# Query parts stored once and told apart in the loads

**Profiler page.** One profiled execution on the slowest core, in us unless ns is written; L12 is line 12 of the kernel. 1 busy time (PEld: TensorE's weight loads), 2 busy tenths in 40 slices (PEclk: granted clock), 3 DMA queues, 4 the chain that ended last, 5 costly groups with the idle time before them and its releaser, 6 DMA issues. The chain is left out here.

```text
span 1738.2 us, 40830 instructions
## 1 busy us (share of the span) xinstructions
PE 1411.3 (81%) x12204; PEld 752.3 (43%) x12205; DVE 1137.8 (65%) x2703; ACT 865.1 (50%) x1382; POOL 655.8 (38%) x1060
## 2 busy tenths in 40 slices
PE   4569999999995658887386899999999954788871
PEld 2223333333332638776332333333333334677771
DVE  7668888888873862222285888888888658422223
ACT  2317777777773023332243377777777820333323
POOL 3302222222321137777443122222222232477774
PEclk9759999999997559999755699999999975699996
DMA  5952221122113201111368122221222141011115
GB/s 162 303 187 61 68 73 60 61 73 66 60 46 102 75 11 46 45 45 44 88 208 291 34 75 61 66 73 60 63 71 65 46 120 37 21 47 45 45 45 160
DMA packets 146064, 143.88 MB, mean 83 GB/s; under 512 B 21136, under 2 KB 130896, under 8 KB 145744
## 3 DMA queue, kind: packets, MB, share of 16 engines
q1 hardware_dynamic: 135952, 123.89, 23.3%
q0 software_dynamic: 9216, 18.89, 3.9%
q10 hardware_dynamic: 832, 0.33, 0.1%
HBM read 71.47 MB, written 70.78 MB: 82 GB/s over the span
## 5 line engine op out<-in xcount | busy, mean ns | idle before, releaser
L932 DVE TENSOR_REDUCE ab_ways<-ab_ring 128x1 f32<-128x512 f32 (+2 forms) x576 | 363.8, 685 | 50.9 <-PE ab_ring L823 30.0
L932 DVE TENSOR_REDUCE aa_ways<-aa_ring 128x1 f32<-128x512 f32 (+2 forms) x576 | 363.8, 685 | 50.8 <-PE aa_ring L823 30.0
L761 ACT ACTIVATE aa_prob<-aa_st 128x1024 f32<-128x1024 f32 (+3 forms) x384 | 296.0, 809 | 91.2 <-PE aa_st L852 85.8
L761 ACT ACTIVATE ab_prob<-ab_st 128x1024 f32<-128x1024 f32 (+3 forms) x384 | 296.0, 809 | 90.0 <-PE ab_st L852 84.4
L725 POOL TENSOR_SCALAR_AFFINE_SELECT ab_prob<-ab_prob 128x512 f32<-128x512 f32 x128 | 81.2, 634 | 297.8 <-ACT ab_prob L761 297.8
L725 POOL TENSOR_SCALAR_AFFINE_SELECT aa_prob<-aa_prob 128x512 f32<-128x512 f32 x128 | 81.2, 634 | 297.8 <-ACT aa_prob L761 297.8
L870 PE MATMUL ab_pv<-ab_prob,v 128*32 128x512 f32 (+3 forms) x1536 | 164.3, 500 | 1.4 <-POOL ab_prob L725 1.0
L870 PE MATMUL aa_pv<-aa_prob,v 128*32 128x512 f32 (+3 forms) x1536 | 164.3, 500 | 1.4 <-POOL aa_prob L725 1.0
L848 PE MATMUL aa_st<-qL,kL 48*128 48x512 bf16 (+3 forms) x768 | 131.1, 331 | 1.6 <-ACT aa_prob L761 1.1
L848 PE MATMUL ab_st<-qL,kL 48*128 48x512 bf16 (+3 forms) x768 | 131.1, 331 | 1.6 <-ACT ab_prob L761 1.1
L852 PE MATMUL aa_st<-qS,kS 48*128 48x512 bf16 (+3 forms) x768 | 130.8, 326 | 0.0
(11 more groups left out here) (318 smaller groups left out, 2464.9 us busy)
## 6 DMA issues: line engine op xcount, KB each, us to landing
qL<-qL_parts SPq DMA_DIRECT2D x128, 96.0 KB
kL<-kL_parts SPq DMA_DIRECT2D x128, 96.0 KB
attention_rows<-aa_oT SPq DMA_DIRECT2D x32, 256.0 KB, 2.0
attention_rows<-ab_oT SPq DMA_DIRECT2D x32, 256.0 KB, 2.0
qS<-qS_parts SPq DMA_DIRECT2D x128, 48.0 KB
kS<-kS_parts SPq DMA_DIRECT2D x128, 48.0 KB
w<-in_w SPq DMA_DIRECT2D x2, 2048.0 KB, 12.9
xnT<-attention_rows SPq DMA_DIRECT2D x8, 512.0 KB, 6.2
```

Source lines behind the costliest of these rows:

```text
L761: nc.scalar.activation(prob[u % PBUF][:, ROWG * x:ROWG * (x + 1), 0:n], st[bank][:, :, 0:n], ACT.Exp, scale=SCALE).then_inc(st_free, 1)
L932: nc.vector.tensor_reduce(dst, src, AX.X, ALU.max).then_inc(ring_free, 1)
```

**Old kernel.**

| | before |
|---|---|
| median of three runs | 1740.41 us |
| profiled execution, its time | 1740.07 us |
| its span | 1738.2 us |
| TensorE (PE) busy | 1411.3 us, 81% |
| VectorE (DVE) busy | 1137.8 us, 65% |
| ScalarE (ACT) busy | 865.1 us, 50% |
| GpSimd (POOL) busy | 655.8 us, 38% |
| moved by all queues | 143.88 MB in 146064 packets |
| loads of parts (qL, kL, qS, kS) | 4 x 128 transfers, 96 KB (L) and 48 KB (S) |

**Task.**

```python
B, S, H, HD = 4, 1024, 16, 8
q, k, v = split_heads(proj_q(x)), split_heads(proj_k(x)), split_heads(proj_v(x))   # B, H, S, HD
scores = jnp.einsum('bhqd,bhkd->bhqk', q, k) / jnp.sqrt(jnp.float32(HD))
scores = jnp.where(jnp.tril(jnp.ones((S, S), dtype=bool)), scores, -jnp.inf)
attn = jax.nn.softmax(scores, axis=-1)
ctx = jnp.einsum('bhqk,bhkd->bhqd', attn, v).transpose(0, 2, 1, 3).reshape(B, S, 128)
x = x + proj_o(ctx)
```

**Modification.** Query parts are stored once each, three rows for a feature, with one transfer a chunk in place of five. The copies that the products need are made in the loads: for each product, each of the two heads side by side has a load of its own that writes every n-th partition. Keys are stored per product as before, and their loads have the same bytes as before. A half of a group has 22 loads (4 of keys, 18 of queries) in place of 8. The bytes of the loads are unchanged; a chunk's stores go from 18 to 12 part rows for a feature.

```diff
--- before.py
+++ after.py
@@ -321,21 +321,31 @@
 
 
 
+
 SLOT_OF = (lambda part: part, lambda part: PARTS - 1 - part)
-PLACES = [[places(products, side, SLOT_OF[side]) for products in (LARGE, SMALL)] for side in range(2)]
-STORES = [sum(len(runs) for runs in PLACES[side]) for side in range(2)]
-NL = 8 * 16
+PLACES = [places(products, 1, SLOT_OF[1]) for products in (LARGE, SMALL)]
+STORES = [1, sum(len(runs) for runs in PLACES)]
+NL = ROWG * (2 + len(LARGE) + len(SMALL)) * 16
 
 
 def load_group(nc, sp, k, loaded, g, par, half):
 
-    for large, q, kk, n in ((True, "qL", "kL", LROWS), (False, "qS", "kS", SROWS)):
+
+    cols = slice(half * CH, (half + 1) * CH)
+    for products, q, kk in ((LARGE, "qL", "kL"), (SMALL, "qS", "kS")):
+        n = len(products)
         for r in range(ROWG):
-            rows = slice(64 * r, 64 * r + n)
-            cols = slice(half * CH, (half + 1) * CH)
-            for dst, dram in ((k[q][par][rows, half, :, :], k[q + "_dram"]), (k[kk][par][rows, :, cols], k[kk + "_dram"])):
-                sp.dma_start(dst, bass.AP(dram.tensor, (g * HG + r) * n * S + half * CH,
-                                          [[S, n], [ROWG * n * S, SLOTS], [1, CH]])).then_inc(loaded[half][par], 16)
+            first, end = 64 * r, 64 * r + n * HD
+            dram = k[kk + "_dram"]
+            sp.dma_start(k[kk][par][first:end, :, cols],
+                         bass.AP(dram.tensor, (g * HG + r) * HD * n * S + half * CH,
+                                 [[S, n * HD], [ROWG * HD * n * S, SLOTS], [1, CH]])).then_inc(loaded[half][par], 16)
+            dram = k["q_dram"]
+            for row, (part, _) in enumerate(products):
+                sp.dma_start(k[q][par][first + row:end:n, half, :, :],
+                             bass.AP(dram.tensor, ((g * HG + r) * HD * PARTS + part) * S + half * CH,
+                                     [[PARTS * S, HD], [ROWG * HD * PARTS * S, SLOTS], [1, CH]])
+                             ).then_inc(loaded[half][par], 16)
 
 
 def project(nc, tag, x, xn, xnT, ident, x_in, results, v_sb, k, loaded, wq, wk,
@@ -512,12 +522,13 @@
                     adder.load(sp, c + adder.buffers)
                 seq, half = divmod(c, S // CH)
                 cols = slice(half * CH, (half + 1) * CH)
-                for s, names in enumerate((("qL", "qS"), ("kL", "kS"))):
-                    sp.wait_ge(third_done, 2 * c + s + 1)
-                    for name, runs in zip(names, PLACES[s]):
-                        for row, slot, n in runs:
-                            sp.dma_start(k[name + "_dram"][seq, :, row:row + n, cols],
-                                         parts[(2 * c + s) % 4][:, slot:slot + n, :]).then_inc(stored[s][c % 2], 16)
+                sp.wait_ge(third_done, 2 * c + 1)
+                sp.dma_start(k["q_dram"][seq, :, :, cols], parts[2 * c % 4][:]).then_inc(stored[0][c % 2], 16)
+                sp.wait_ge(third_done, 2 * c + 2)
+                for name, runs in zip(("kL", "kS"), PLACES):
+                    for row, slot, n in runs:
+                        sp.dma_start(k[name + "_dram"][seq, :, row:row + n, cols],
+                                     parts[(2 * c + 1) % 4][:, slot:slot + n, :]).then_inc(stored[1][c % 2], 16)
             for s in range(2):
                 for i in range(2):
                     sp.wait_ge(stored[s][i], 16 * STORES[s] * (N // 2))
@@ -1485,8 +1496,8 @@
         b_bq, b_bk, b_bkd = sb("b_bq", [P, 1]), sb("b_bk", [P, 1]), sb("b_bkd", [64, 1])
         b_bv, b_bo = sb("b_bv", [P, D]), sb("b_bo", [P, D])
 
-        large = {n: nc.dram_tensor(f"{n}_parts", (B, D, len(LARGE), S), BF16).ap() for n in ("qL", "kL")}
-        small = {n: nc.dram_tensor(f"{n}_parts", (B, D, len(SMALL), S), BF16).ap() for n in ("qS", "kS")}
+        part_rows = {n: nc.dram_tensor(f"{n}_parts", (B, D, rows, S), BF16).ap()
+                     for n, rows in (("q", PARTS), ("kL", len(LARGE)), ("kS", len(SMALL)))}
 
         o_dram = nc.dram_tensor("attention_rows", (GROUPS, P, S), F32).ap()
         r_dram = nc.dram_tensor("attention_sums", (B, H, S), F32).ap()
@@ -1519,7 +1530,7 @@
         consts.update(o_dram=o_dram, r_dram=r_dram, sums=sums, inverse=inverse, cT=xnT[:],
                       spread=xn[:].rearrange("p t d -> p (t d)"))
         results = [Results(nc, ctx, layer, consts) for layer in "ab"]
-        consts.update({n + "_dram": d for n, d in (*large.items(), *small.items())})
+        consts.update({n + "_dram": d for n, d in part_rows.items()})
 
         with ExitStack() as c2:
             sem = lambda n: c2.enter_context(nc.semaphore(n))
```

**After the run.** New time over old: 1.3772, so slower.

| | before | after |
|---|---|---|
| median | 1740.45 us (4 runs) | 2396.89 us (2395.44 to 2397.2, 4 runs) |
| ratio to before | | 1.3772, 95% interval 1.3748 to 1.3796 |
| span of the profiled execution | 1738.2 us | 2395.0 us |
| TensorE busy | 1411.3 us | 1575.3 us |
| mean granted clock of TensorE | 0.872 | 0.76 |

What follows compares the result with a forecast made beforehand. The prediction took a loop of query loads on SyncE's queue to bound attention: 28 groups at 6.2 us more, 174 us, less about 10 us for starts and slack, projections zero, giving 1904 us, range 1830 to 1975.

Steps and rivals of the forecast that it cites:

- the main item: Attention, query loads on SyncE's queue: 44 a group instead of 16, taking 20.2 us at 0.46 us each.
- an issue priced at 0.46 us: SyncE's queue: eight loads a half, from 297.62 to 301.30, gave 0.46 us each, filled by the load instruction's own cost.
- outer bound: SyncE's queue in attention: at 0.50 us an issue, the loads would add about 225 us.
- The stretch from TensorE's need for the high half to the next low loads: Attention, each group: from the first product with past keys (313.84) to the next low loads (323.98), 10.14 us.
- landing term: Attention, loads of a group: about 2.3 us to land, as small loads land a little sooner than 2.9 us.
- the forecast loss of 6.2 us a group: Attention, groups 2 to 15 of both layers: 32.6 us a group, 6.2 over 26.4, 174 us in all.
- The projections were put at zero: Projections: smaller stores might give perhaps 10 us a layer, but 28 more issues ahead of them cost 13 us; net zero.
- 10 us for starts and slack: Both layers: about 10 us taken off the 174 us for starts of layers and slack.
- The loop: Attention: low loads, high loads on the same queue, TensorE's need for the high half, next low loads; 32.6 us a turn.
- The wait for the low half: Attention, each group: the low half is late too, but inside the wait for the high half, so nothing is added.
- The estimate for another price: SyncE's queue in attention: at 0.40 us an issue the loop is 30.0 us and adds about 100 us.
- the prediction's other side: Attention: at 0.31 us an issue, 44 loads take 13.6 us, the loop hides, total 1728 us; faster given 0.04.

**Why the prediction was wrong.**

The forecast was 1904 us in a range of 1830 to 1975; the kernel took 2396.89 us. The direction and the path were right, and the price of the main item was too low by some 40%.

**Main cause.** The change loads each product's query parts into every sixth or third partition, and SyncE's queue takes 0.697 us to issue such a load, against 0.322 us for a wide query load of before. The 44 loads of a group fill that queue for 34.4 us, longer than the 26.4 us in which TensorE works off a group, so the issuing queue becomes what bounds attention: a group takes 48.1 us. With neighbouring partitions as destination and all else left alone, an issue took 0.278 us and the kernel 1851.24 us; the stride is worth 546 of the 656 us. The remaining 110 us are the greater number of loads, less what the stores save.

**The step that failed: an issue priced at 0.46 us.** The prediction took that from the eight wide loads of a half, gaps included, and applied it to loads of another form. Its outer bound was 0.50 us. Measured with the gaps they are 34.4 / 44 = 0.78 us. That makes 34.4 us of loads where 20.2 were forecast, 14.2 us a group and 28 x 14.2 = 398 us in all. The trace of before had a warning: the send of the row maxima, also a form of its own, took 0.71 us an issue on the same queue. There was no reason to hold 0.46 us for a price of any load.

**A second term left out: the clock.** The stretch from TensorE's need for the high half to the next low loads was put at 10.14 us, as before; it took 12.15 us (347.71 to 359.86), since TensorE comes back from a wait of 5.7 us at a granted clock of 0.50, the lower level of 1.2 GHz, and reaches 0.98 only some 5 us later. That is 2.0 us a group, 56 us in all. The Trainium skill (TensorE: Matmul & The Clock Gate, What's actually happening) gives 1.2 GHz as the clock of an idle array; the trace agrees in that the granted clock is 0.61 and 0.50 behind the two waits of a group, where attention before ran at 1.00. Against it stands a landing term a little too long, 2.3 us for a measured 1.6. The sum of the three, 14.2 + 2.0 - 0.7 = 15.5 us, is the gap between the forecast loss of 6.2 us a group and the measured 21.8. Over 28 groups that is some 435 of the 493 us by which the forecast was short; the rest is the next term.

**The projections were put at zero, less 10 us for starts and slack; the parts ahead of the results' first stores lost 47 us.** The loads of group 0 stand on the queue ahead of the last four chunks' stores, as the prediction said. They took from 55.36 to 86.11 us, where 16 loads took 8.1 us, and ScalarE waited 24.4 us for a store of query parts to free its buffer; in the second layer it was 18.4 us. The 44 loads of group 1 stand ahead of the first send of row maxima, and no term of the forecast had that: TensorE waits 8.2 us for this send, and the first scores start 32.9 us behind the first products for maxima (107.5 to 140.4), where it was 24.1 us (95.1 to 119.2) before. So one part of this term failed by the same price of an issue, and the other was not in the sum.

**What held.** The loop was the right one: low loads start when unit (1,3) has its scores (the second query half with key block 3), high loads follow on the same queue, TensorE waits for them, and only then come the next low loads. 34.4 + 1.6 + 12.15 = 48.15 us, and 48.12 were measured. The wait for the low half does lie inside it, 10.3 us at the start of a group. The estimate for another price came near as well: at 0.40 us an issue the prediction gave about 100 us more, and with neighbouring partitions, 18.2 / 44 = 0.41 us, the kernel took 111 us more. That agreement is partly luck, as the loop that binds there is another one, which the prediction didn't count: low loads 9.1 us, landing 1.5, and 20.4 us from the start of a group to the next low loads, 2.4 us over the 18.0 of before, at a granted clock of 0.83 instead of 1.00. The gain of the stores is real as well: with query parts stored once and eight wide loads a half, the kernel took 1723.49 us, 16 us less than before, and the prediction's other side named 1728.

**What to carry to other kernels.**

Price a transfer's issue by its form, and not by its bytes or by a neighbour on the same queue: find a load of the same form in a trace, or measure one, before many of them are put on one queue. Moving a rearrangement from few stores to many loads trades bytes that nobody waits for against issues on a queue whose order other work hangs on. Count the issues of a loop turn and hold their sum against that turn's length; here 16 wide loads took 7.3 of a group's 26.4 us, and 44 loads, 36 of them strided, took 34.4 us and set the pace.

**What the runs showed of the hardware.**

- On this queue a load into neighbouring partitions was issued in 0.28 us (8 partitions) to 0.38 us (48), and in 0.64 to 0.83 us when it wrote every second, third or sixth partition. The landing time was 2.9 us either way. Why a strided destination costs more to issue isn't shown by any run, nor why 24 partitions at every second cost 0.829 and 16 cost 0.640. Stride isn't the only form that costs some 0.70 us: the send of the row maxima takes 0.71, into three neighbouring partitions from 24.
- The Trainium skill (DMA: Bandwidth & Descriptors, Issuing engines are not separate DMA queues) says that the time in which a sequencer initiates a transfer is usually small relative to the transfer. Here it was 0.70 us of 2.9 for one load, and the issues in a row, not the transfers, set the time.
- A short wait cost more than itself: with loads into neighbouring partitions 2.1 us of idle TensorE a group were followed by some 9 us at a granted clock of 0.61 to 0.67, and the group lost 4.45 us.
